# A deformable convolution on one core: the ninth bilinear weight is placed as 1 less the other eight, and offset loads put the tap outermost

## The chip, the cores and the metric

The kernel runs on 1 core of one Trainium2 chip. The metric is device time in microseconds (us) of one execution, as the median of several runs. Traces come from a profiled execution of the same program; times in them are counted from the start of its span. Engines are PE (TensorE, matmuls), DVE (VectorE), ACT (ScalarE), POOL (GpSimd) and SP (SyncE, which here only issues transfers). A name with a q behind it, as SPq, is the engine's sequencer, which issues DMAs. The core has 16 DMA engines.

## The reference, cut to what matters

The input x has 8 images of 32 channels, 112 x 112 pixels, float32. Two residual blocks follow each other: a normalised convolution with batch norm, and then a deformable convolution on the normalised result.

```
x = x + clip(leaky(batchnorm(conv1x1(conv3x3(groupnorm(x))))))
v = groupnorm(x)
offset = conv3x3(v, w_off) + b_off              # 18 numbers a pixel: dy, dx for nine taps
for each tap k = (ki, kj):
    py = row - 1 + ki + offset[2k];  px = column - 1 + kj + offset[2k + 1]
    sample_k = bilinear(v, py, px)              # zero outside the image
x = x + sum over k of w[:, :, k] . sample_k + b
```

Where an offset is at most 1 in size, the sample of a tap is a sum over the 3 x 3 pixels around the tap's place. The weight of a pixel is a product of one of three numbers in y and one of three in x: relu(-o), 1 - |o| and relu(o). The three add up to 1, and so do the nine products. Samples that reach farther are done by separate code at the end.

## The kernel before

Images are handled in two groups of four, with 4 x 32 = 128 channels in the partitions. The first half of the program does the first convolution, the statistics and the residual, then the convolution for the offsets in chunks of eight rows (NCH = 14 a group): POOL mixes lines (L680), PE convolves (L1330), DVE and ACT combine, SP stores (store_offsets). Offsets go to a scratch in DRAM, l_scratch, laid out by row, tap and kind. The normalised images go to g_scratch by two large DMAs of ACT, one a group; that of group 0 (g1_stored[0]) must end before POOL mixes lines of group 1 and before the memory of group 0 is used for other things.

The second half is the loop over 29 units (DU) of two steps each (HALVES), 58 steps. A unit covers eight rows of lines of a group, a step one half of the width. For a unit:

- SP loads the offsets into o_back, 72 partitions of line, pair and tap, by four DMAs (load_offsets, L503). The outermost dimension on the DRAM side is the pair, of 2; in SBUF it is 18 partitions.
- ACT makes the three numbers of each offset (L815, reach); the first such instruction of a unit waits for its offsets. POOL completes the middle one (L710) and multiplies all nine products for each of four images (weigh, L721) into `weight`.
- SP stores the products to w_scratch, one DMA an image and half, eight in all (store_weights, L513). Runs of 60 numbers are written from 72 partitions, nine runs a partition.
- SP loads them back, by step, into `rows` (load_rows, L523): four DMAs, each to 18 partitions (nine weights of two line pairs) of one of four quarters of 32 partitions.
- PE places the weights (place_hats, L1370): three jobs a step, in which a table of 0 and 1 (place_sb) of 18 rows is multiplied by `rows`, so that each weight stands at its pixel of a window of 4 x 8. ACT (L837) and DVE (L1164) copy the result out; the next job needs both copies. PE also turns windows (L1355), samples (L1382) and convolves (L1392) in each step.

SP works in program order. For a unit (serve) that order is: wait until all weights of the next unit are stored (weights_stored, L530); wait for the step's placings and load the next rows (next_rows, L534); load the residual x1 (L539) and a strip of pixels (L496); two images' weight stores; wait for the other step's placings and load the next rows; the offsets for a later unit; the other two images' weight stores; the store of the result (L557). The offsets loaded are those that ACT asks for in its next step. One ACT instruction of L815 follows each of its copies of L837.

The memory of `rows`, `weight` and others lies in `images`, where group 0 was, and the names in the trace say images for them.

Of the kernel before, what the change touches and what calls it, by code (L numbers as in the profile page):

```python
# [33 lines left out]
P = 128  # L34
B, C, H, W = 8, 32, 112, 112
TAPS = 9
IB = P // C
# [11 lines left out]
UP = IB * CH  # L49
NJ = 3  # L50
JJ = NJ * NJ
COLS = TAPS * BS * BS


LY, LX = 2, 6
# [3 lines left out]
NW = 10  # L59
HALVES = -(-(W + LY) // (LX * NW))  # L60
PART = NW * LX
# [78 lines left out]
def build(nc, x, wbin, w1x1, params, woff, wdef, ident, spread, place,  # L140
          inside, diag, select, pixel, firsts, from_end, out):
    with ExitStack() as ctx:
# [9 lines left out]
        def scratch(name, shape, dt=F32):  # L152
            return nc.dram_tensor(name, shape, dt, kind="Internal").ap()
# [3 lines left out]
        g1_dram = scratch("g1_scratch", (P, (RU * DU + NJ - 1) * PITCH + BESIDE))  # L157
        o_dram = scratch("o_scratch", (UNITS, UP, SN))
        l_dram = scratch("l_scratch", (1, BLANKS * P * BLANK))
        w_dram = scratch("w_scratch", (HALVES * DU, IB, JJ, OBACK * PART))  # L160

        images = sb("images", [P, FULL])
        kernels = sb("kernels", [P, (TAPS + 3) * (P + UP)])
# [42 lines left out]
            return flat.rearrange(f"p ({' '.join(names)}) -> p {' '.join(names)}", **dict(zip(names, shape)))  # L206

        hats = instead(P, IB * NW * SLOTS)
        rows = instead(P, 2, NPAIR, TAPS * PART)
        weight = instead(OBACK, IB, NJ, NJ, BOTH)  # L210
        above = instead(P, HALVES, TAPS, LY * PART)
        taken[0] = LEN
# [94 lines left out]
        weight_ready = sem("weight_ready")  # L307
        weight_stored = [sem(f"weight_stored{b}") for b in range(IB)]
        rows_landed = sem("rows_landed")
        strip_landed = both("strip_landed")  # L310
        window_ready = sem("window_ready")
        x1_landed = both("x1_landed")
# [113 lines left out]
        def _(sp):  # L426
# [71 lines left out]
            def load_offsets(unit, a):  # L498
                src = l_dram[0:1, bass.ds(unit * RU * OROW, RU * OROW)]
                for q in range(2):  # L500
                    for ly in range(LY):
                        own, first = (q * LY + ly) * NPAIR * TAPS, (q * NPAIR * LY + ly) * TAPS
                        sp.dma_start(o_back[own:own + NPAIR * TAPS, a, 0:OBLK], bass.AP(  # L503
                            tensor=src.tensor, offset=src.offset + first * OBLK,
                            ap=[[LY * OROW, NPAIR], [OBLK, TAPS], [1, OBLK]])).then_inc(offsets_in[a], 16)

            def store_weights(unit, images_of):
                own = w_dram[bass.ds(unit * HALVES, HALVES), :, :, :]
                for b in images_of:
                    sp.wait_ge(weight_ready, IB * unit + b + 1)  # L510
                    sp.sem_inc(waits_over, 1)
                    for h in range(HALVES):
                        sp.dma_start(own[h, b, :, :].rearrange("j (p n) -> p j n", n=PART),  # L513
                                     weight[:, b, :, :, h * PART:(h + 1) * PART].rearrange(
                                         "p y x n -> p (y x) n")).then_inc(weight_stored[b], 16)

            by_line = w_dram.rearrange("t b j (q l n) -> t b (j q) l n", q=2, l=LY)

            def load_rows(t):
                for e in range(2):  # L520
                    for ly in range(LY):
                        first = (e * LY + ly) * C
                        sp.dma_start(rows[first:first + JJ * 2, :, :, :].rearrange("p b q n -> p b (q n)"),  # L523
                                     by_line[bass.ds(t, 1), 2 * e:2 * e + 2, :, ly, :].rearrange(
                                         "o b m n -> (o m) b n")).then_inc(rows_landed, 16)

# [64 lines left out]
            for n in range(NCH):  # L591
                store_offsets(NCH + n, n % 2)
                if n == SOON:
                    store_weights(0, range(IB))
                    weights_stored(0)
                    load_rows(0)
                    load_offsets(2, 0)
            sp.wait_ge(g1_stored[1], 16)
# [54 lines left out]
        def _(pool):  # L653
# [69 lines left out]
                        some(flat, b * BOTH, (step, NJ), (0, NJ), (1, BOTH)), ALU.mult).then_inc(weight_ready, 1)  # L723

            pool.wait_ge(g1_stored[0], 16)
            for n in range(NCH):
                mix_lines(1, G - 1, n, n % 2, n == NCH - 1)
                if n == 1:
                    complement(0, reaches[1])
                elif 2 <= n < 2 + IB:  # L730
                    weigh(0, reaches[1], [n - 2], True)
                elif n == 2 + IB:
                    cut(0, 0, 0, True)
                elif n == SOON:
                    complement(1, reaches[1])
                elif SOON < n <= SOON + IB:
                    weigh(1, reaches[1], [n - SOON - 1])
# [572 lines left out]
        def _(pe):  # L1310
# [48 lines left out]
            def place_hats(j):  # L1359

                for k in range(2):
                    for q in range(NPAIR):
                        for e in range(2):
                            for ly in range(LY):
                                first, lx = (e * LY + ly) * C, 2 * j + k
                                r, c = slice(first, first + JJ * 2), slice(q * 2 * Q, (q + 1) * 2 * Q)
                                moving = some(rows[r, 0, q, lx * NW:], 0,
                                              (NPAIR * TAPS * PART, 2), (PART, TAPS), (1, NW))
                                dst = some(ps[c, e * LY + ly, :], k, (2 * NW * TAPS, 2), (2, TAPS), (2 * TAPS, NW))
                                mm = pe.matmul(dst, place_sb[r, lx, :], moving, start=True, stop=True)  # L1370
                mm.then_inc(place_done, 1)
# [126 lines left out]
def constants():  # L1498

    p = np.arange(P)  # L1500
    ident = np.eye(P, dtype=np.float32)
    spread = (p[:, None] % C == p[None, :] % C).astype(np.float32) / IB

    place = np.zeros((2, LY, C, LX, 2, WY, WX), np.float32)
    for lx, ly, jy, jx, quad in itertools.product(range(LX), range(LY), range(NJ), range(NJ), range(2)):
        place[:, ly, (jy * NJ + jx) * 2 + quad, lx, quad, ly + jy, lx + jx] = 1

    kinds = np.arange(UP)
    k, yx, b = kinds // (2 * IB), kinds // IB % 2, kinds % IB
    r, c = np.meshgrid(np.arange(BS), np.arange(BS), indexing="ij")  # L1510
    inside = np.where(yx[:, None, None] == 0, r + k[:, None, None] // NJ - 1, c + k[:, None, None] % NJ - 1)
    diag = (np.arange(IB * TAPS) == (b * TAPS + k)[:, None]).astype(np.float32)
    select = np.zeros((UP, 2, P), np.float32)
    select[kinds, yx] = 1
    steps = np.arange(2 * SPAN) - SPAN
    pixel = np.stack([steps - (p[:GN] // GX)[:, None], steps - (p[:GN] % GX)[:, None]], axis=1)

    first = np.clip(BS * np.arange(STRIPS) + FRAME - (1 + NEAR), 0, H + 2 * FRAME - NEAR_Y * GY)
    first_y = np.concatenate([FRAME + GY * np.arange(GIY), (first[:, None] + GY * np.arange(NEAR_Y)).ravel(),
                              np.zeros(GIY)])  # L1520
    first_x = np.concatenate([FRAME + GX * np.arange(GIX), first, np.zeros(GIX)])
    firsts = np.concatenate([first_y, first_x]).astype(np.int32)[None]
    return (ident, spread, place.reshape(P, LX, 2 * Q), inside.astype(np.float32), diag, select,
            pixel.astype(np.float32), firsts, np.arange(UNITS * BX, 0, -1, dtype=np.float32)[None])
# [34 lines left out]
```

## Time and profile before

| | |
|---|---|
| runs, us | 1602.0, 1604.51, 1603.31; median 1603.31 |
| the profiled execution, us | 1612.89, with a span of 1611.1 |
| mean granted clock of PE | 0.916 |
| PE busy | 1298.0 us, 81% |
| DVE busy | 925.7 us, 57% |
| POOL busy | 680.6 us, 42% |
| ACT busy | 580.9 us, 36% |
| queue of SP and ACT (hardware_dynamic) | 226,450 packets, 186.93 MB, 50.2% of 16 engines' span |

Busy shares are means over stages with different limits, so the stages are read one by one: first the chain of work that ended last, then who waited for whom, then one unit of the loop in order of time. A wait is listed with the one that ended it. A DMA has two times: how long its engine's sequencer took to issue it, and how long it took until it landed.

### The profile page before, as it was taken

To read this page: it belongs to the slowest core of one execution; us is meant where nothing else is said; L and a number is where in the kernel's file an instruction comes from. 1 tells how busy PE (TensorE), PEld (TensorE's weight loads), DVE (VectorE), ACT (ScalarE), POOL (GpSimd) and SP (SyncE) were. 2 spreads that over 40 slices of the span, in tenths; PEclk is the share of its full clock that TensorE was granted. 3 is DMA by queue.
4 is the path that set the end of the run, shared out by engine and by line. 5 is a ranking of instruction groups with operands and counts; after the bars stand their busy time and mean duration, and the time that the engine had idled before them with its cause. 6 is when DMAs were issued, how large, how long until landed. Compare 5 with 4: busy or idle time off the path is not lost.

```text
span 1611.1 us, 71586 instructions
## 1 busy us (share of the span) xinstructions
PE 1298.0 (81%) x30612; PEld 796.9 (49%) x30613; DVE 925.7 (57%) x1215; ACT 580.9 (36%) x755; POOL 680.6 (42%) x510
## 2 busy tenths in 40 slices
PE   0899999409995997688888888988988888889932
PEld 0455455203331332356666666666666666656711
DVE  4556654576763542456656665666656656666752
ACT  1000000131110220355555555555555555554411
POOL 3545454107643756043454454454354354444000
PEclk9999999759997999689989999999999989999965
DMA  9900000174556228556767666767667767668300
GB/s 251 340 0 0 0 0 0 58 267 132 156 168 228 61 65 247 104 104 145 144 139 149 142 136 142 143 140 150 138 135 152 141 134 153 140 137 159 89 12 7
DMA packets 227595, 201.73 MB, mean 125 GB/s; under 512 B 182804, under 2 KB 202350, under 8 KB 227314
## 3 DMA queue, kind: packets, MB, share of 16 engines
q1 hardware_dynamic: 226450, 186.93, 50.2%
q10 hardware_dynamic: 528, 13.70, 2.0%
q0 software_dynamic: 592, 0.83, 0.2%
q8 instruction: 8, 0.13, 0.0%
q14 instruction: 17, 0.14, 0.0%
HBM read 101.90 MB, written 99.52 MB: 125 GB/s over the span
## 4 chain that ended last, share of the span: by engine, by line
PE 46%; DMA 25%; SPq 17%; issue 6%; DVE 4%; ACT 1%; POOL 1%; ACTq 1%; DVEq 0%; POOLq 0%
PE ps L1330 29%; DMA images<-w_scratch 9%; DMA w_scratch<-images 8%; SPq L513 7%; PE ps L1392 6%; PE ps L1370 6%; SPq L503 4%; SPq L523 4%; PE ps L1382 2%; DMA o_back<-l_scratch 2%; DMA early<-in_x 2%; DMA l_scratch<-mixing 1%; DMA images<-in_x 1%; DMA g_scratch<-images 1%; PE ps L1355 1%
## 5 line engine op out<-in xcount | busy, mean ns | idle before, releaser
L1330 PE MATMUL ps<-mixing,kernels 128*128 128x448 f32 (+1 forms) x1344 | 519.5, 550 | 120.3 <-POOL mixing L680 114.3
L1330 PEld LDWEIGHTS ps<-mixing,kernels 128*128 128x128 f32 (+1 forms) x1344 | 227.2, 170 | 411.4 <-issue 283.4
L680 POOL TENSOR_TENSOR mixing<-images 128x560 f32 (+1 forms) x224 | 273.8, 1253 | 300.3 <-PE ps L1330 130.1
L1382 PE MATMUL ps<-images,early 32*32 32x108 f32 x18560 | 281.1, 273 | 17.5 <-issue 7.0
L703 POOL COPY windows<-strips 128x640 f32<-128x640 f32 x116 | 81.4, 733 | 492.9 <-PE ps L1355 492.9
L1382 PEld LDWEIGHTS ps<-images,early 32*32 32x32 f32 x18560 | 241.2, 106 | 71.2 <-issue 59.8
L1164 DVE COPY images<-ps 128x720 f32<-128x720 f32 x177 | 160.7, 908 | 194.9 <-PE ps L1370 193.9
L1392 PE MATMUL ps<-images,w 64*64 64x224 f32 x4176 | 257.6, 379 | 0.0
L1370 PE MATMUL ps<-images,place_sb 18*64 18x180 f32 x5664 | 161.9, 337 | 99.2 <-ACT images L837 55.6
L1159 DVE COPY images<-ps 128x648 f32<-128x648 f32 x174 | 157.9, 908 | 109.2 <-PE ps L1382 103.1
L782 ACT ACTIVATE early<-ps,chan 128x448 f32<-128x448 f32 (+1 forms) x56 | 35.3, 631 | 474.7 <-PE ps L1330 455.9
L832 ACT COPY images<-ps 128x648 f32<-128x648 f32 x174 | 133.7, 769 | 188.3 <-PE ps L1382 185.8
L987 DVE TENSOR_TENSOR early<-early,ps 128x448 f32<-128x448 f32 (+1 forms) x112 | 64.4, 615 | 231.0 <-PE ps L1330 231.0
L1392 PEld LDWEIGHTS ps<-images,w 64*64 64x64 f32 x4176 | 149.6, 139 | 79.3 <-issue 47.8
L1370 PEld LDWEIGHTS ps<-images,place_sb 18*64 18x64 f32 x5664 | 102.2, 136 | 153.0 <-issue 152.9
L837 ACT COPY images<-ps 128x720 f32<-128x720 f32 x177 | 143.0, 808 | 93.4 <-PE ps L1370 91.0
L721 POOL TENSOR_TENSOR images<-reached 72x1080 f32<-72x1080 f32 x60 | 148.3, 2490 | 14.5 <-DMA w_scratch<-images 11.1
L721 POOL TENSOR_TENSOR images<-mixing 72x1080 f32<-72x1080 f32 x56 | 138.3, 2490 | 3.7 <-POOL mixing L710 3.7
L951 DVE BATCH_NORM_STATS2 stats<-images (+1 forms) x168 | 95.7, 618 | 30.4 <-DMA images<-in_x 17.3
L815 ACT ACTIVATE reached<-o_back 72x480 f32<-72x480 f32 x90 | 96.7, 1085 | 38.5 <-DMA o_back<-l_scratch 32.3
L815 ACT ACTIVATE mixing<-o_back 72x480 f32<-72x480 f32 x84 | 90.7, 1085 | 34.6 <-DMA o_back<-l_scratch 29.1
L1355 PE MATMUL ps<-ident_sb,windows 128*128 128x128 f32 x590 | 76.6, 277 | 5.5 <-issue 2.6
(103 smaller groups left out, 724.2 us busy)
## 6 DMA issues: line engine op xcount, KB each, us to landing
w_scratch<-images SPq DMA_DIRECT2D x232, 151.9 KB
images<-w_scratch SPq DMA_DIRECT2D x232, 151.9 KB
strips<-g_scratch SPq DMA_DIRECT2D x29, 581.0 KB, 7.0
kernels<-x_scratch SPq DMA_DIRECT2D x58, 232.0 KB, 6.4
x_scratch<-images SPq DMA_DIRECT2D x28, 464.0 KB, 2.8
images<-in_x SPq DMA_DIRECT2D x8, 1568.0 KB, 15.1
early<-in_x SPq DMA_DIRECT2D x28, 448.0 KB, 3.8
out<-mixing SPq DMA_DIRECT2D x55, 224.0 KB, 3.8
```

The costliest lines, as they stand in the source:

```text
L513: sp.dma_start(own[h, b, :, :].rearrange("j (p n) -> p j n", n=PART), weight[:, b, :, :, h * PART:(h + 1) * PART].rearrange("p y x n -> p ...
L680: nc.gpsimd.tensor_tensor(mixed[:, a, i, :].rearrange("p (r x) -> p r x", r=LINES), lines(images, g, n, one), lines(images, g, n, other), ...
L721: nc.gpsimd.tensor_tensor(weight[:, b, :, :, :], some(flat, (IB + b) * BOTH, (0, NJ), (step, NJ), (1, BOTH)), some(flat, b * BOTH, (step, ...
L815: nc.scalar.activation(dst, src, kind, scale=scale).then_inc(reach_ready, 1)
L832: nc.scalar.copy(dst, src).then_inc(samp_act, 1)
L837: nc.scalar.copy(dst, src).then_inc(hats_act, 1)
L1159: nc.vector.tensor_copy(dst, src).then_inc(samp_dve, 1)
L1164: nc.vector.tensor_copy(dst, src).then_inc(hats_dve, 1)
L1330: mm = pe.matmul(conv_ps[a][0:m, i, :], kernel, mixed[:, a, i, ky * W // 2:ky * W // 2 + HALFC], start=(ky == 0), stop=(ky == 2))
L1370: mm = pe.matmul(dst, place_sb[r, lx, :], moving, start=True, stop=True)
L1382: mm = pe.matmul(dst, turned[q, w, c], hats[q, at:at + SLOTS], start=True, stop=True)
L1392: mm = pe.matmul(ps[c, 6 + q, 0:acc_n], w3[r, k, :], some(sampled[r, :], k * LINE + (half * HALF + ky) * PART + kx, (PART, HALF), (1, HALF ...
```

## The change

The store and the load leave out the ninth weight: w_scratch has eight (SENT) in place of nine, a store writes eight runs a partition, and a row load goes to 16 partitions in place of 18. The two partitions of the ninth weight hold 1.0: POOL fills all of `rows` with it once, ahead of the mixing of group 1, and SP waits for that (ones_set) before the first row load. In the table of place_sb, each of the eight weights gets a further entry, -1 at the place of the ninth, and the row of ones has 1 there. The matmuls keep 18 rows.

The offset loads name the tap first and the pair second on the DRAM side, so the outermost dimension is 9 instead of 2; the partitions of o_back then go by tap and pair, and with them the order inside `rows`, whose view and the matmul's access follow.

```diff
+SENT = JJ - 1
-        w_dram = scratch("w_scratch", (HALVES * DU, IB, JJ, OBACK * PART))
+        w_dram = scratch("w_scratch", (HALVES * DU, IB, SENT, OBACK * PART))
-        rows = instead(P, 2, NPAIR, TAPS * PART)
+        rows = instead(P, 2, TAPS, NPAIR * PART)
...
-                            ap=[[LY * OROW, NPAIR], [OBLK, TAPS], [1, OBLK]])).then_inc(offsets_in[a], 16)
+                            ap=[[OBLK, TAPS], [LY * OROW, NPAIR], [1, OBLK]])).then_inc(offsets_in[a], 16)
...
-                                         "p y x n -> p (y x) n")).then_inc(weight_stored[b], 16)
+                                         "p y x n -> p (y x) n")[:, 0:SENT, :]).then_inc(weight_stored[b], 16)
...
-                        sp.dma_start(rows[first:first + JJ * 2, :, :, :].rearrange("p b q n -> p b (q n)"),
+                        sp.dma_start(rows[first:first + SENT * 2, :, :, :].rearrange("p b t n -> p b (t n)"),
...
                     weights_stored(0)
+                    sp.wait_ge(ones_set, 1)
                     load_rows(0)
...
             pool.wait_ge(g1_stored[0], 16)
+            nc.gpsimd.memset(rows.rearrange("p b t n -> p (b t n)"), 1.0).then_inc(ones_set, 1)
             for n in range(NCH):
                 mix_lines(1, G - 1, n, n % 2, n == NCH - 1)
...
-                                moving = some(rows[r, 0, q, lx * NW:], 0,
-                                              (NPAIR * TAPS * PART, 2), (PART, TAPS), (1, NW))
+                                moving = some(rows[r, 0, 0, q * PART + lx * NW:], 0,
+                                              (TAPS * NPAIR * PART, 2), (NPAIR * PART, TAPS), (1, NW))
...
         place[:, ly, (jy * NJ + jx) * 2 + quad, lx, quad, ly + jy, lx + jx] = 1
+        if jy * NJ + jx < SENT:
+            place[:, ly, (jy * NJ + jx) * 2 + quad, lx, quad, ly + NJ - 1, lx + NJ - 1] = -1
```

## Rows read from the trace of the kernel before

**Rows 1.** The page: its span, and the shares of the chain by engine.

```profile
span 1611.1 us, 71586 instructions
...
PE 46%; DMA 25%; SPq 17%; issue 6%; DVE 4%; ACT 1%; POOL 1%; ACTq 1%; DVEq 0%; POOLq 0%
```

**Rows 2.** Waits of all engines: who waited for whom, us, times, longest.

```profile
PE ps L1370 <- ACT images L837: 55.6, 25, 2.8
PE ps L1370 <- DMA images<-w_scratch: 41.2, 40, 5.8
ACT reached L815 <- DMA o_back<-l_scratch: 32.3, 11, 3.4
ACT mixing L815 <- DMA o_back<-l_scratch: 29.1, 11, 3.0
```

**Rows 3.** Waits of SP's queue, from 704 to 1455 us.

```profile
SPq L530 <- DMA w_scratch<-images: 41.2, 26, 2.3
```

**Rows 4.** Timeline of SP, 905 to 943: start, us, line, what, count.

```profile
905.78 1.78 SPq L523 DMA_DIRECT2D images<-w_scratch  x4
...
918.43 1.75 SPq L523 DMA_DIRECT2D images<-w_scratch  x4
920.55 3.25 SPq L503 DMA_DIRECT2D o_back<-l_scratch  x4
924.13 7.13 SPq L513 DMA_DIRECT2D w_scratch<-images  x4
...
935.67 1.77 SPq L523 DMA_DIRECT2D images<-w_scratch  x4
```

**Rows 5.** Timeline of SP: row loads of the first and last regular unit.

```profile
696.61 1.02 SPq L523 DMA_DIRECT2D images<-w_scratch  x3
...
1447.64 1.41 SPq L523 DMA_DIRECT2D images<-w_scratch  x4
```

**Rows 6.** Stretches: us; PE, PEld, DVE, ACT, POOL busy; clock, DMA share, GB/s.

```profile
1513.00:1515.00 2.00, 1.81 (x145) 1.53 (x144) 2.00 (x3) 0.71 (x1) 0.00 (x0) 1.00 0.57 151
...
928.20:929.20 1.00, 1.00 (x44) 0.58 (x36) 1.00 (x1) 0.00 (x0) 0.73 (x2) 1.00 0.12 48
...
671.00:673.00 2.00, 2.00 (x132) 1.78 (x121) 1.97 (x2) 2.00 (x3) 0.00 (x0) 0.50 1.07 139
```

**Rows 7.** DMA issues: what, count, KB each, us to landing where known.

```profile
images<-w_scratch SPq DMA_DIRECT2D x232, 151.9 KB
...
o_back<-l_scratch SPq DMA_DIRECT2D x116, 65.2 KB
...
g_scratch<-images ACTq DMA_DIRECT2D x1, 6728.0 KB, 22.8
```

**Rows 8.** The chain in order of time: start, us, what (a DMA until it landed).

```profile
623.44 22.41 DMA l_scratch<-mixing
...
677.72 11.48 DMA images<-w_scratch
...
923.17 7.69 DMA o_back<-l_scratch
```

**Rows 9.** Timeline of PE and of ACT, 912 to 944; in brackets the wait before.

```profile
913.07 0.87 PE L1370 MATMUL ps<-images,place_sb 18*64 18x180 f32 x32 [1.94 <-DMA images<-w_scratch]
...
926.25 0.87 PE L1370 MATMUL ps<-images,place_sb 18*64 18x180 f32 x32
...
932.93 1.51 PE L1370 MATMUL ps<-images,place_sb 18*64 18x180 f32 x32 [2.41 <-ACT images L837]
...
931.05 1.07 ACT L815 ACTIVATE reached<-o_back 72x480 f32<-72x480 f32 x1 [3.02 <-DMA o_back<-l_scratch]
```

**Rows 10.** POOL: a fill at the start, and the first mixing of group 1.

```profile
L654 POOL MEMSET mixing<- 128x1500 f32 x1 | 1.3, 1348 | 0.3 <-POOLq L1552 0.3
...
512.79 8.76 POOL L680 TENSOR_TENSOR mixing<-images 128x560 f32<-128x560 f32 x8 [22.10 <-DMA g_scratch<-images]
```

**Rows 11.** Timeline of PE near the end of the loop: first placings of two steps.

```profile
1518.63 0.86 PE L1370 MATMUL ps<-images,place_sb 18*64 18x180 f32 x32
...
1530.80 0.87 PE L1370 MATMUL ps<-images,place_sb 18*64 18x180 f32 x32
```

**Rows 12.** Weight stores: issue time, ns, least, median and most; first and last.

```profile
L513 SPq DMA_DIRECT2D w_scratch<-images x232: 312/1547/4652, 602.8 to 1491.7; - x116
```

More of the change, by code:

```diff
@@ L309, in build @@
         rows_landed = sem("rows_landed")
+        ones_set = sem("ones_set")
         strip_landed = both("strip_landed")
```

## Prediction

> **What bounds the kernel now.** Read the split by engine first: TensorE is busy 81% of the span, yet the chain that ended last runs through PE for only 46%, through DMA for 25% and through the DMA-issuing sequencer of SP for 17% [rows 1]. So a loop of transfers paces a PE that has little left to wait with. The list of waits says where: PE waits 55.6 us in 25 pieces for ACT's copy of placed hats (L837) and 41.2 us in 40 pieces for the row load; ACT itself waits 32.3 + 29.1 us for the offsets [rows 2]. SP, in the main loop, waits 41.2 us in 26 pieces for the weights to be stored [rows 3]. All of this is in the loop over 29 units of two steps each.
>
> Now one unit in order of time. SP issues the row loads of one step at 905.78, those of the next at 918.43, directly behind them the four offset loads (920.55) and four weight stores (924.13), and only when these stores have landed the row loads of the next unit, at 935.67 [rows 4]. That is 29.89 us; from the first regular unit (696.61) to the last (1447.64) it is 25 units in 751.0 us, 30.04 us each [rows 4, 5]. The reader is to see that the load at 935.67 ends a queue that began at 918.43.
>
> How fast does that queue move? Where only rows flow, the 16 DMA engines are busy 0.57 of the time and move 151 GB/s; where only offsets flow, 0.12 and 48 GB/s; where only weights are stored, 139 GB/s [rows 6]. Shares of 9/16 = 0.56 and 2/16 = 0.125: a row load (18 outermost rows) uses nine engines, an offset load (two outermost groups) two. Sizes are 151.9 and 65.2 KB of 1,024 bytes [rows 7]. Four offset loads hold their two engines 4 x 66.8 kB / 48 GB/s = 5.6 us; four stores take 4 x 155.5 / 139 = 4.5 us. The last offset load lands at 923.17 + 7.69 = 930.86 [rows 8], so rows were gone by about 925.3; 930.9 + 4.5 = 935.4, and SP goes on at 935.67. The sum closes: **the two engines with all the offsets hold back the stores behind them, and the stores hold back the next rows**. The same late offsets stop ACT: it waits 3.02 us until 931.05, and PE's third placing starts at 932.93 after 2.41 us of idleness instead of close behind the second [rows 9]. After it PE's clock is down: that placing takes 1.51 us where the one at 926.25 took 0.87 [rows 9].
>
> The Trainium skill ("DMA: Bandwidth & Descriptors", Why a DMA increments its semaphore by 16 and not by 1) has a DMA of SP run on the largest number up to 16 that divides the slowest dimensions of both sides. That gives 2 and 9 for the old shapes, as the shares show, and 9 and 16 for the new.
>
> **The change part by part.**
>
> Offset loads, nine outermost groups instead of two, over the same bytes. If nine engines each kept the 24 GB/s that two show, 267 kB take 1.2 us; at the rate that nine engines have in the row loads (151 GB/s) 1.8 us. I take 2.0, nearer the row loads, because the destination is again 18 neighbouring partitions. The queue is shorter by 3.6 us (3.4 to 4.4).
>
> Weight stores, eight of nine weights: 4 x 138.2 / 139 = 4.0 us instead of 4.5, so -0.5 us behind the offsets. The stores of the other half of the unit also shrink; they lie ahead of the odd step's rows, where PE's own work ends at the same time (926.25 is reached without a wait [rows 9]), so I count nothing.
>
> Row loads, 16 partitions instead of 18, on 16 engines instead of nine. Bytes: -11%. If engines were the limit, the 4 x 155.5 / 151 = 4.1 us would become 4.1 x 9/16 = 2.3. But each of the nine engines moves 151 / 9 = 17 GB/s where each of two moved 24: something shared already slows them, so more engines on the same destination should gain little. I take 0, with a bound of -1.8 us, and on the other side an unknown growth (a rival below). The Trainium skill ("SBUF — State Buffer", Door 1: The DMA port swizzle) is against a gain too: by it four neighbouring partitions share one DMA port of 27.2 GB/s, and 16 partitions reach four ports. An estimate from that page is 138.2 / 109 = 1.27 us per load, 5.1 us for four, the same bytes per port as before. The trace's 151 GB/s lies near the 136 that the rule allows one load of 18 partitions. By the rule the sum stays as it is, by free engines it is the first rival's.
>
> SP's issuing: an offset load takes SP about 0.8 us (3.25 for four [rows 4]), a row load 0.44. With shorter lists per engine about 0.3 us less each, 1.3 us in all; the queue is later than SP there, so nothing on the path.
>
> The ninth weight: PE multiplies the same 18 partitions by a table with -1 in it, with the same shapes. 0. POOL still computes all nine products. 0. The fill with 1.0 on POOL is 2,160 elements; 1,500 took 1,348 ns [rows 10], so 1.9 us. It stands between the end of the store of group 0 and the first mixing, while POOL has just waited 22.10 us for that store [rows 10] and PE waits on POOL: +1.9 us on the path in full. SP's new wait for it stands in the ninth of the 14 chunks that follow: 0.
>
> Sum for a unit, from the row load at 918.43. Rows gone at 925.3, offsets at 927.3, stores at 931.3, and between 0.3 and 1.2 us until SP issues (the stores' tail on twelve engines instead of two is the unknown): 931.6 to 932.5. PE's side: the offsets land near 927.6, before ACT asks for them at 928.03 (931.05 less its wait of 3.02 [rows 9]), so the stall goes, and the placing that starts at 926.25 is done as fast as that of the step before, 918.43 - 913.07 = 5.36 us until SP issues [rows 4, 9]: 931.6. Both sides come out together; **what is late next is the row load itself**, some 7.3 us from issue to PE (905.78 to 913.07 [rows 4, 9]), while PE's own work after the placings takes 12.17 - 5.36 = 6.8 in a quiet step [rows 11]. I take 932.5 instead of 935.67: -3.2 us a unit, 25 units: -80 us.
>
> Before the loop: the first step's rows land 11.48 us after the last issue and a store of offsets 22.41 us [rows 8], both behind offset loads on the two engines. The rows gain 3.6 + 1.0 (eight stores), about -4.5 us (0 to -5.7). The store shares its engines with the 6,728 KB store of group 1 [rows 7], which doesn't change: -1.5 (0 to -4).
>
> Sum: -80 + 1.9 - 4.5 - 1.5 = -84 us. The profiled execution took 1612.89 us, its span 1611.1 [rows 1], the median of three runs is 1603.31; I take the difference as it is from the median: 1519, **forecast 1520 us**. With -2.4 to -4.1 a unit its own range is 1493 to 1545.
>
> **The rivals.**
>
> *Engines did limit the rows.* For it: nine of 16 engines were used. Against it: 17 GB/s an engine beside 24. Then rows arrive some 2 us earlier and PE is the bound: 13.18 us for one step (913.07 to 926.25, no wait) and 12.17 for the other (1518.63 to 1530.80, where nothing is stored) [rows 9, 11], 25.35 a unit, -4.6: -115 and the prologue, 1485 us. The rule "Use all 16 engines" of the Trainium skill ("DMA: Bandwidth & Descriptors", Rules for kernel authors) points this way.
>
> *SP's issuing of the stores becomes the bound.* The four take SP 7.13 us (924.13 [rows 4]). If that is the stores' own pace and not the queue ahead of them, only the 1.3 us of the offset issues come off: -33 us and the prologue, 1567. Against it: one store's issue takes between 0.31 and 4.65 us, 1.55 at the median [rows 12], and the same instruction varies so only if it waits for room in the queue.
>
> *The loads keep their engines.* If the new order doesn't spread the offsets, the stores' 0.5 us remain: -12 us, 1591, or no change.
>
> *Slower: rows crowd.* Sixteen engines write into the same few partitions, and the rows then lie ahead of the unit's other loads (x1 and the strip) on every engine; before, seven engines were free of rows. A row load is waited for twice a unit. If four go from about 4.1 to 5.7 us, 1.6 us more twice, the 3.2 us are eaten; beyond that it is slower. At +2.5 us: 2 x 2.5 - 3.2 = +1.8 a unit, +45: about 1645. For it: the drop from 24 to 17 GB/s an engine. Against it: the total still rose from 48 to 151.
>
> **How the numbers follow.** Forecast 0.57, engines-limit 0.17, SP-bound 0.14, no spread 0.05, crowding 0.07. The range takes in the first three, 1485 and 1567 with some room: 1475 to 1575. Faster by over 0.2% (about what a measurement can tell from no change): the first three and a little of the fourth, 0.90; same 0.03; slower 0.07.
>
> **What would show it.** In the changed profile, with offsets alone in flight, the DMA share should be above 0.12; ACT's wait for offsets and PE's wait for L837 should be nearly gone; the row load that follows the stores should come 26.4 to 27.6 us after the one a unit before; PE's wait for rows should stay or grow, as it is next in line. Rows that land in about 5 us from issue instead of 7 mean the first rival, four stores still at 7 us of SP the second. I am wrong if the offsets' stall goes and the unit stays near 30 us.

## The result, and the profile after

The changed kernel takes 1491.47 us at the median of four runs (1488.39 to 1493.82) beside 1602.65 us for the kernel before in the runs beside it (1601.98 to 1604.51): a ratio of 0.930, interval 0.928 to 0.932, or 111 us less. The forecast was 1520 us, range 1475 to 1575. The sign was right; the gain was 1.3 times what the sum gave. The profiled execution took 1491.62 us, its mean granted clock was 0.937 (0.916 before).

The page of the changed kernel, its span, its chain by engine, and one group of instructions (busy us, mean ns, idle time before):

```profile
span 1489.8 us, 71586 instructions
PE 47%; DMA 22%; SPq 15%; issue 8%; DVE 5%; ACT 1%; POOL 1%; ACTq 1%; DVEq 1%; POOLq 0%
L820 ACT ACTIVATE reached<-o_back 72x480 f32<-72x480 f32 x90 | 97.5, 1095 | 0.0
```

These answer to [rows 1, 2]. The transfers' part of the chain went from 25% to 22%, SP's from 17% to 15%. ACT's wait for the offsets (32.3 us on this line before) is 0.0.

PE's list of waits (us in total, times, longest), the one entry of the placing that is left:

```profile
PE ps L1375 <- DMA images<-w_scratch: 24.8, 27, 2.0
```

Before, PE waited 41.2 us here for rows and 55.6 us for ACT's copy [rows 2]. The second is out of the list, and the first is smaller, not larger. SP's own waits from 687 to 1335, the loop:

```profile
SPq L537 <- PE ps L1375: 60.4, 26, 13.1
SPq L533 <- DMA w_scratch<-images: 52.0, 32, 2.7
```

SP waits once a unit for the placings. For the stored weights it waits 52.0 us in 32 pieces, up to 2.7 us each; this is the wait of [rows 3], 41.2 us then. In a loop that is 108 us shorter, SP still stands at the stores. One unit on SP (start, duration, what it issues), the same place as [rows 4]:

```profile
893.66 1.93 SPq L526 DMA_DIRECT2D images<-w_scratch  x4
...
898.42 5.32 SPq L516 DMA_DIRECT2D w_scratch<-images  x4
905.82 1.91 SPq L526 DMA_DIRECT2D images<-w_scratch  x4
908.10 3.80 SPq L506 DMA_DIRECT2D o_back<-l_scratch  x4
912.24 2.28 SPq L516 DMA_DIRECT2D w_scratch<-images  x4
...
919.39 1.94 SPq L526 DMA_DIRECT2D images<-w_scratch  x4
```

From the unit's first row load to its second it is 12.16 us (12.65 before), from the second to the next unit's first 13.57 us (17.24 before). The four stores behind the offsets take SP 2.28 us where they took 7.13. PE in the same stretch, three of its placings (in brackets the wait before):

```profile
900.45 0.87 PE L1375 MATMUL ps<-images,place_sb 18*64 18x180 f32 x32 [0.66 <-DMA images<-w_scratch]
...
913.15 0.87 PE L1375 MATMUL ps<-images,place_sb 18*64 18x180 f32 x32 [0.27 <-DMA images<-w_scratch]
...
917.36 0.87 PE L1375 MATMUL ps<-images,place_sb 18*64 18x180 f32 x32
```

The last of the three is the third placing of the step whose rows were issued at 905.82. It follows without a wait and takes 0.87 us; before, it had waited 2.41 us and then took 1.51 [rows 9]. The wait for rows is 0.66 and 0.27 us, 1.94 in [rows 9].

The whole loop, first and last regular unit on SP, against [rows 5]:

```profile
687.16 1.72 SPq L526 DMA_DIRECT2D images<-w_scratch  x4
...
1329.92 1.75 SPq L526 DMA_DIRECT2D images<-w_scratch  x4
```

That is 642.76 us for 25 units, 25.71 each, beside 30.04. So the spans differ by 121.3 us: 9.45 ahead of the loop (696.61 to 687.16), 108.3 in it (751.03 to 642.76), 3.6 behind it. The profiled execution of the kernel before lay 10 us above its median, hence 111 by the medians.

The chain of the changed kernel, 880 to 945: the long pieces of transfers, one of PE and one of SP (start, us):

```profile
888.40 4.84 DMA w_scratch<-images
...
895.26 5.06 DMA images<-w_scratch
...
900.45 0.87 PE ps L1375 x32
...
908.10 0.88 SPq L506
...
913.93 5.07 DMA w_scratch<-images
...
921.00 4.87 DMA images<-w_scratch
```

From one piece of stores (888.40) to the next (913.93) is one unit, so the chain goes round once a unit: stores land, SP loads rows, PE does its three placings, and SP then issues the second row load, the offsets and the next stores in a line. The second row load is issued when PE's placings end, the first when the stores have landed. The transfer of the offsets is no longer a piece of the chain (7.69 us in [rows 8]), but SP's issuing of them is (L506): on the page it has 6% of the span, where it had 4% before.

### The profile page after: what moved, and what is told of

It is laid out like the page before. It is cut to its first block, busy times and chain, and to the rows that moved or that the text cites. A ratio compares the mean times of both kernels' runs of the same rounds, so it can differ in the third digit from the quotient of the medians.

```text
span 1489.8 us, 71586 instructions
## 1 busy us (share of the span) xinstructions
PE 1253.4 (84%) x30612; PEld 774.4 (52%) x30613; DVE 921.2 (62%) x1215; ACT 583.6 (39%) x755; POOL 685.3 (46%) x511
## 4 chain that ended last, share of the span: by engine, by line
PE 47%; DMA 22%; SPq 15%; issue 8%; DVE 5%; ACT 1%; POOL 1%; ACTq 1%; DVEq 1%; POOLq 0%
PE ps L1335 31%; DMA w_scratch<-images 9%; DMA images<-w_scratch 9%; PE ps L1397 6%; PE ps L1375 6%; SPq L506 6%; SPq L526 4%; SPq L516 2%; PE ps L1387 2%; DMA early<-in_x 2%; DMA l_scratch<-mixing 1%; DMA images<-in_x 1%; PE ps L1360 1%; SPq L436 1%; POOL mixing L684 1%
## 5 line engine op out<-in xcount | busy, mean ns | idle before, releaser
L1387 PE MATMUL ps<-images,early 32*32 32x108 f32 x18560 | 261.3, 264 | 16.7 <-DVE mixing L1198 8.1
L1387 PEld LDWEIGHTS ps<-images,early 32*32 32x32 f32 x18560 | 229.3, 103 | 58.8 <-issue 51.3
L1397 PE MATMUL ps<-images,w 64*64 64x224 f32 x4176 | 242.3, 361 | 0.0
L1397 PEld LDWEIGHTS ps<-images,w 64*64 64x64 f32 x4176 | 143.4, 133 | 73.1 <-issue 45.7
L1375 PE MATMUL ps<-images,place_sb 18*64 18x180 f32 x5664 | 157.2, 329 | 27.5 <-DMA images<-w_scratch 24.8
L725 POOL TENSOR_TENSOR images<-reached 72x1080 f32<-72x1080 f32 x60 | 148.8, 2499 | 13.5 <-DMA w_scratch<-images 10.1
L1375 PEld LDWEIGHTS ps<-images,place_sb 18*64 18x64 f32 x5664 | 98.6, 133 | 79.6 <-issue 79.5
## 6 DMA issues: line engine op xcount, KB each, us to landing
w_scratch<-images SPq DMA_DIRECT2D x232, 135.0 KB
images<-w_scratch SPq DMA_DIRECT2D x232, 135.0 KB
```

The costliest lines, as they stand in the source:

```text
L725: nc.gpsimd.tensor_tensor(weight[:, b, :, :, :], some(flat, (IB + b) * BOTH, (0, NJ), (step, NJ), (1, BOTH)), some(flat, b * BOTH, (step, ...
L1387: mm = pe.matmul(dst, turned[q, w, c], hats[q, at:at + SLOTS], start=True, stop=True)
L1397: mm = pe.matmul(ps[c, 6 + q, 0:acc_n], w3[r, k, :], some(sampled[r, :], k * LINE + (half * HALF + ky) * PART + kx, (PART, HALF), (1, HALF ...
```

## The experiments

Each kernel starts from the changed one (line numbers are its own) unless the text says otherwise. "Unit" is the time from the first regular row load to the last, divided by 25, as above.

| kernel | median us | ratio to before (interval) | unit us |
|---|---|---|---|
| before | 1602.65 | 1 | 30.04 |
| the change | 1491.47 | 0.930 (0.928 to 0.932) | 25.71 |
| e1 offsets alone | 1540.96 | 0.961 (0.957 to 0.964) | 27.70 |
| e2 ninth weight and rows alone | 1557.29 | 0.971 (0.968 to 0.974) | 28.12 |
| e4 nine weights stored | 1517.18 | 0.947 (0.942 to 0.951) | 26.66 |
| e9 rows alternate | 1471.32 | 0.917 (0.914 to 0.920) | 24.97 |
| e11 nine engines, alternate | 1508.30 | 0.939 (0.936 to 0.942) | 26.53 |
| e10 three edits | 1465.67 | 0.913 (0.911 to 0.916) | 24.69 |

### The two halves of the change apart

**e1: the offset loads alone.** All nine weights are stored and loaded, nothing is filled with 1, and the table has no -1 in it:

```
-SENT = JJ - 1
+SENT = JJ
...
-                    sp.wait_ge(ones_set, 1)
...
-            nc.gpsimd.memset(rows.rearrange("p b t n -> p (b t n)"), 1.0).then_inc(ones_set, 1)
```

> Only the offset loads are changed (tap outermost, with the order in rows that follows from it); nine weights are stored and loaded to 18 partitions, and nothing is filled. Theory of the prediction: the two engines with all the offsets held ACT and the stores; this part alone is worth about 3 us in each of 25 units and some 5 us before the loop, so 1515 to 1530 us, and ACT's wait for offsets and PE's wait for its copy are gone. The rest of the measured gain (to 1491) would then belong to the ninth weight. Rival: the offsets explain the whole gain, and the smaller stores and loads are hidden: 1488 to 1500.

Measured 1540.96 us, above the range that was expected. Its first and last regular row load, and its wait for rows:

```profile
687.71 1.38 SPq L526 DMA_DIRECT2D images<-w_scratch  x4
...
1380.18 1.43 SPq L526 DMA_DIRECT2D images<-w_scratch  x4
```

```profile
PE ps L1373 <- DMA images<-w_scratch: 64.2, 51, 6.5
```

The unit is 692.47 / 25 = 27.70, 2.34 us less than before. The wait for the offsets is gone and the wait for rows grows from 41.2 to 64.2 us: here the prediction's "what is late next is the row load" holds word for word.

**e2: the ninth weight alone.** The offset loads and the order of `rows` go back to what they were:

```
-        rows = instead(P, 2, TAPS, NPAIR * PART)
+        rows = instead(P, 2, NPAIR, TAPS * PART)
...
-                            ap=[[OBLK, TAPS], [LY * OROW, NPAIR], [1, OBLK]])).then_inc(offsets_in[a], 16)
+                            ap=[[LY * OROW, NPAIR], [OBLK, TAPS], [1, OBLK]])).then_inc(offsets_in[a], 16)
```

> Only the ninth weight is changed (eight stored and loaded to 16 partitions, the fill with 1.0, the table); offsets keep two outermost groups. Theory of the prediction: stores give 0.5 us a unit, row loads 0 to 0.5 us twice, the offsets' stall stays: 1567 to 1592 us, with PE's wait for ACT's copy near 50 us as before. Rival (sixteen engines make the row loads much faster, as in the prediction's first rival): 1545 or less.

Measured 1557.29 us, more of a gain than was expected. Its loop and its waits:

```profile
694.07 1.72 SPq L526 DMA_DIRECT2D images<-w_scratch  x4
...
1397.01 1.75 SPq L526 DMA_DIRECT2D images<-w_scratch  x4
```

```profile
PE ps L1375 <- ACT images L842: 52.7, 25, 2.5
```

The unit is 702.94 / 25 = 28.12, 1.92 us less. The offsets are still late (52.7 us behind ACT), so this half of the change works on something else: rows and stores. The two halves add up, 2.34 + 1.92 = 4.26 of the 4.33 measured together.

**e4: all nine weights stored, eight loaded.** This splits e2's half into stores and rows; the loads' view of w_scratch leaves the ninth out:

```
-        w_dram = scratch("w_scratch", (HALVES * DU, IB, SENT, OBACK * PART))
+        w_dram = scratch("w_scratch", (HALVES * DU, IB, JJ, OBACK * PART))
...
-                                         "p y x n -> p (y x) n")[:, 0:SENT, :]).then_inc(weight_stored[b], 16)
+                                         "p y x n -> p (y x) n")).then_inc(weight_stored[b], 16)
```

> The changed kernel, but all nine weights are stored as before; eight are loaded. It separates the stores' size from the row loads. Theory of the prediction: stores are half a microsecond longer in each unit, on the path: +10 to +15 us, 1501 to 1507. Rival (the stores also hold up the rows of the odd step, the 1.1 us a unit that the prediction missed): +25 to +35 us, 1517 to 1527. Second rival (stores are hidden now): 1489 to 1494.

```profile
689.40 1.72 SPq L526 DMA_DIRECT2D images<-w_scratch  x4
...
1356.02 1.76 SPq L526 DMA_DIRECT2D images<-w_scratch  x4
```

Above are the first and last row load of e4: 666.62 / 25 = 26.66 us. In the mean the smaller stores are worth 26.66 - 25.71 = 0.95 us a unit, some 26 us in the time, and the row loads 27.70 - 26.66 = 1.04. SP's timeline shows in which half of a unit this lies. The first half goes from the unit's first row load to its second, the second half on to the next unit's first; the offsets are in the second. Medians of the 25 units, us:

| kernel | first half | second half |
|---|---|---|
| before | 12.64 | 17.29 |
| e1 | 12.61 | 14.75 |
| e4 | 12.16 | 14.11 |
| the change | 12.11 | 13.57 |

The smaller stores take 0.54 us off the second half and leave the first as it was. The rest of the 0.95 lies in four of e4's 25 first halves, of 13.61 to 15.14 us. One of them on PE (in brackets the wait before), and the whole of it in the windows view (columns as in [rows 6]):

```profile
748.59 0.87 PE L1375 MATMUL ps<-images,place_sb 18*64 18x180 f32 x32 [1.75 <-DMA images<-w_scratch]
...
750.95 1.50 PE L1375 MATMUL ps<-images,place_sb 18*64 18x180 f32 x32
```

```profile
741.78:756.63 14.85, 12.91 (x438) 8.87 (x418) 7.27 (x10) 6.89 (x10) 6.91 (x5) 0.79 0.86 152
```

PE waits 1.75 us for rows, then its clock falls from 2.4 to 1.2 GHz (0.79 is the mean of the stretch), and a placing takes 1.50 us instead of 0.87. In the other three PE had waited 1.60 to 1.76 us. In the loop of the change (690 to 1330) the granted clock is 1.00. So e4's time lies close to that of the rival in which the stores hold up the odd step's rows, but not for its reason: the first halves of e4 are not longer as a rule, and a few of them run at the lower clock.

**e6: the fill later.** The fill moves behind the second mixing of group 1:

```
-            nc.gpsimd.memset(rows.rearrange("p b t n -> p (b t n)"), 1.0).then_inc(ones_set, 1)
...
                 if n == 1:
+                    nc.gpsimd.memset(rows.rearrange("p b t n -> p (b t n)"), 1.0).then_inc(ones_set, 1)
```

> The changed kernel with the fill of rows moved behind the second mixing of group 1, where POOL waits for PE anyway. Theory of the prediction: the fill's 1.9 us were on the path in full, so 1489 to 1490 us. Rival: PE was not held by it, or POOL's later work is: 1491 to 1494.

Measured 1487.95 us, ratio 0.929 (0.926 to 0.932). The interval overlaps that of the change, so the times don't resolve it. The trace does for the start of group 1. POOL in the change, with the fill ahead of the first mixing:

```profile
513.86 1.90 POOL L730 MEMSET images<- 128x2160 f32 x1 [20.96 <-DMA g_scratch<-images]
```

PE's first matmul of group 1 in the change:

```profile
516.90 13.37 PE L1335 MATMUL ps<-mixing,kernels 128*72 128x448 f32 x31 [16.52 <-POOL mixing L684]
```

and in e6:

```profile
514.92 11.38 PE L1335 MATMUL ps<-mixing,kernels 128*72 128x448 f32 x22 [14.82 <-POOL mixing L684]
```

The fill took the 1.90 us that were forecast, and PE started 1.98 us sooner without it. Whether all of that reaches the end stays open.

### Do the engines limit the row loads?

**e3a and e3b: eight and sixteen engines for the same bytes.** Each row load is cut into two, one for each image; e3a also pads the scratch rows, so that the two sides split as 8 by 2 and not as 16. e3b, in short:

```
+                        for b in range(2):
+                            sp.dma_start(rows[first:first + SENT * 2, b, :, :].rearrange("p t n -> p (t n)"),
+                                         by_line[bass.ds(t, 1), 2 * e + b, :, ly, :].rearrange(
+                                             "o m n -> (o m) n")).then_inc(rows_landed, 16)
```

e3a has the same loop, `PAD = 60`, and a source of `ap=[[w_row, SENT], [LY * w_line, 2], [1, w_line]]`.

> The changed kernel with each row load split by line pair of images into two (eight loads a step instead of four), each with eight outermost groups, so that it should run on eight engines; the scratch has 60 unused numbers a row for that. To be read against the same split on sixteen engines. Theory of the prediction (something that the engines share limits the row loads, so their number matters little): within 10 us of that run. Rival (the engines limit them): a row load is 1.5 us or more longer twice a unit, so 60 us or more slower than that run.

> The changed kernel with each row load split in two (eight loads a step), each with sixteen outermost partitions: the control for eight engines. SP issues four more loads of about 0.45 us a step; if these come before the last data are due anyway (a load of a step moves for about 4 us), 1491 to 1515; if every issue delays the landing, +1.8 us twice a unit: about 1580.

Measured 1745.80 us (ratio 1.088, 1.086 to 1.091) for eight and 1552.78 us (0.968, 0.961 to 0.974) for sixteen. That looks like a verdict for the engines, and isn't. The row loads' issue on SP in e3a (shortest, median and longest ns, first and last start):

```profile
L530 SPq DMA_DIRECT2D images<-w_scratch x464: 686/709/1044, 614.6 to 1645.7; - x155
```

and in e3b:

```profile
L527 SPq DMA_DIRECT2D images<-w_scratch x464: 323/328/1252, 614.7 to 1456.9; - x155
```

One issue takes SP 709 ns in the padded form and 328 in the other at the median; eight of them are 5.7 and 2.6 us of issuing, where the change has four. So SP's issuing moved along with the number of engines, and PE's mean granted clock did too (0.870 and 0.910); the pair is inconclusive. The control itself came out between its two expectations, 61 us above the change. What the pair shows is that an issue's cost depends on the shape.

**e9: the same four loads in another order.** Four of a step go to partitions 0, 32, 64, 96 in turn; with the two loops swapped the order is 0, 64, 32, 96:

```
-                for e in range(2):
-                    for ly in range(LY):
+                for ly in range(LY):
+                    for e in range(2):
```

> The changed kernel with the four row loads issued in another order: partitions 0, 64, 32, 96 instead of 0, 32, 64, 96. Nothing else moves. Theory A (loads to neighbouring quarters of 32 partitions share the way into SBUF and loads 64 apart do not, so alternating ones overlap): rows land up to 1 us earlier, -10 to -25 us, 1466 to 1481. Theory B (what limits the row loads is on the DRAM side or in the engines): no change, 1488 to 1494.

Measured 1471.32 us, 20 us less than the change, with the same bytes, the same shapes and the same sixteen engines. Its loop and its chain:

```profile
684.14 1.67 SPq L526 DMA_DIRECT2D images<-w_scratch  x3
...
1308.49 1.75 SPq L526 DMA_DIRECT2D images<-w_scratch  x4
```

```profile
885.33 4.50 DMA images<-w_scratch
```

The unit is 624.35 / 25 = 24.97. The rows of the unit's first load land 4.50 us after the last issue, where the change had 5.06. Late in the loop no weights are stored and no offsets loaded. A stretch there that starts 2.1 us after SP issued the first of four row loads, at the same place of the program (us, busy PE, PEld, DVE, ACT, POOL, granted clock, DMA share, GB/s), in the kernel before:

```profile
1513.80:1515.30 1.50, 1.31 (x107) 1.07 (x100) 1.31 (x2) 0.71 (x1) 0.00 (x0) 1.00 0.56 112
```

in the change:

```profile
1393.00:1394.50 1.50, 1.31 (x108) 1.07 (x99) 1.32 (x2) 0.71 (x1) 0.00 (x0) 1.00 1.00 115
```

and in e9:

```profile
1371.50:1373.00 1.50, 1.31 (x108) 1.07 (x100) 1.28 (x2) 0.71 (x1) 0.00 (x0) 1.00 1.09 135
```

SP issues the store of the result 0.6 us into each of the three. At this place nine engines (a share of 0.56) move 112 GB/s, sixteen that are busy all the time 115, and with the other order 135. The 151 of [rows 6] belongs to a stretch that starts earlier in the load. The rate varies within a load, so these stretches compare orders and don't give the rate of a whole load: over 2.5 us from near the first data on the change moves 164 GB/s (1391.90 to 1394.40) and e9 175 (1370.40 to 1372.90). That busy engines wait for something that neighbouring loads share is an inference. The order of sources changes with the loops as well; no run kept the one and changed the other, so that it is the destination is the likelier reading and not proven.

**e11: nine engines, alternating.** e1 with the two loops swapped:

```
-SENT = JJ - 1
+SENT = JJ
...
-                for e in range(2):
-                    for ly in range(LY):
+                for ly in range(LY):
+                    for e in range(2):
```

> The kernel with the offset loads alone changed (nine weights, 18 partitions, so nine engines for a row load), with the four row loads issued in alternating order (partitions 0, 64, 32, 96). It asks whether nine engines had anything to spare. Theory A (what limits a row load is the way into neighbouring partitions, not the number of engines): alternating helps nine engines as it helped sixteen, rows land 0.3 to 1 us earlier, -10 to -25 us against the 1541 us of the same kernel in the old order, 1516 to 1531. Theory B (nine engines are the limit): no change, 1537 to 1545.

Measured 1508.30 us, 32 us less than e1, unit 26.53 us instead of 27.70. The order alone takes more off than e4's sixteen engines and eight loaded weights do (24 us, 1517.18). So nine engines weren't at their limit. What sixteen engines add beyond the fewer bytes no run separates, as both changed together.

### Can the offsets be taken off the path altogether?

**e5, e7: the offsets in the other half of the unit.** Their block moves ahead of the strip's load, where SP waits anyway (e7 also has e6's edit):

```
+                if more >= 4:
+                    sp.wait_ge(reach_ready, HALVES * NJ * (unit + 3))
+                    sp.sem_inc(waits_over, 1)
+                    load_offsets(unit + 4, a)
```

> The changed kernel with the offset loads issued by SP ahead of the first two images' weight stores of a unit instead of behind the second row load. In the changed kernel's trace SP issues row loads, offsets (3.6 us) and stores one after the other, and the next row load waits 5 us for the last store. Theory: this line of issues now sets the unit; with the offsets out of it stores land 3.6 us earlier, the next row load waits for PE's placings alone and comes about 1.0 us earlier: -15 to -28 us, 1463 to 1477. Rival: the offsets delay the stores ahead of the second row load and that load itself (SP has about 2 us to spare there): no gain or a loss, 1490 to 1510.

> The offsets issued earlier and the fill moved, together. If both theories hold: 1461 to 1475 us. If the parts only add, it is the sum of the two differences measured apart.

Measured 1508.30 us (0.940, 0.937 to 0.942) and 1507.39 (0.940, 0.937 to 0.942): 17 and 16 us more than the change. SP in e5:

```profile
899.18 1.92 SPq L526 DMA_DIRECT2D images<-w_scratch  x4
...
903.23 3.77 SPq L506 DMA_DIRECT2D o_back<-l_scratch  x4
...
908.09 3.54 SPq L516 DMA_DIRECT2D w_scratch<-images  x4
911.97 2.12 SPq L526 DMA_DIRECT2D images<-w_scratch  x4
```

The stores now start 8.91 us after the row load instead of 4.76, and the next row load comes after 12.79 us instead of 12.16. That half of the unit had no room either: the offsets stand ahead of stores in both places.

**e8: the offsets behind the stores.** The same block moves from ahead of the second group of stores to the head of `serve`, and so behind these stores and the output, ahead of the next unit's wait for stored weights:

```
             def serve(unit, a, more, g=None):
+                if more >= 4:
+                    sp.wait_ge(reach_ready, HALVES * NJ * (unit + 3))
+                    sp.sem_inc(waits_over, 1)
+                    load_offsets(unit + 4, a)
```

> The changed kernel with the offset loads issued at the head of a unit's work on SP, ahead of the wait for the stored weights, where SP stands idle for about 2 us. The stores that the next rows wait for are then issued 3.7 us earlier, and nothing new stands between the unit's two row loads. Theory (the changed kernel's unit is set by row loads, offsets and stores issued in a line): the first row load comes right after PE's placings, 1.0 to 1.1 us a unit earlier than now: -22 to -28 us, 1463 to 1470. Rival (the row load is slowed by offsets in flight before it, as where they stood ahead of the second row load): 1485 to 1505.

Measured 1496.14 us (0.933, 0.930 to 0.935): no gain. The time is in the rival's range, but rows aren't slowed: in e8's chain they land 4.99 us after their last issue (897.50), 5.06 in the change. SP in e8, from a unit's second row load on:

```profile
881.84 1.91 SPq L526 DMA_DIRECT2D images<-w_scratch  x4
884.08 4.40 SPq L516 DMA_DIRECT2D w_scratch<-images  x4
888.83 1.70 SPq L560 DMA_DIRECT2D out<-mixing  x2
891.28 3.87 SPq L506 DMA_DIRECT2D o_back<-l_scratch  x4
895.91 1.92 SPq L526 DMA_DIRECT2D images<-w_scratch  x4
```

The stores are issued by 888.48, but the next row load comes at 895.91, 14.07 us after the last, because SP first issues its way through output and offsets: 1.91 + 4.40 + 1.70 + 3.87 = 11.88 us of issuing in a line. Where the queue is not, SP itself is the bound.

**e10: alternate rows as in e9, offsets as in e8, fill as in e6.** The part that e6 and e8 have not shown above:

```
-                for e in range(2):
-                    for ly in range(LY):
+                for ly in range(LY):
+                    for e in range(2):
...
-                if more >= 4:
-                    sp.wait_ge(reach_ready, HALVES * NJ * (unit + 3))
-                    sp.sem_inc(waits_over, 1)
-                    load_offsets(unit + 4, a)
```

> Offsets at the head of the unit, row loads in alternating order and the fill moved, together. A unit cannot fall below PE's own time between row loads, about 24.75 us (two placings of 5.07 and 7.4 and 7.2 us of other work) instead of 25.71: at most -24 us from the loop and -3.5 from the fill, 1464 to 1470. If alternating brings nothing: 1462 to 1470 from the other two. If the offsets' new place brings nothing either: 1485 to 1490.

Measured 1465.67 us, 137 us less than before, and the best of all: 26 us below the change. Against e9 alone (1471.32) it is 6 us, of which the fill may be some 3.5 (e6); the intervals of e9 and e10 overlap. PE's wait for rows is 5.1 us (24.8 in the change, 10.1 in e9), and SP's wait for the stored weights, from 690 to 1300, is nearly gone:

```profile
PE ps L1375 <- DMA images<-w_scratch: 5.1, 13, 0.6
```

```profile
SPq L533 <- DMA w_scratch<-images: 2.6, 2, 2.3
```

SP now waits for PE's placings (51.0 us in 28 pieces there), and the unit of 24.69 us is about the 24.75 that was estimated for PE's own work.

## Why the prediction held in its sign and range, and where it missed

The main step held. The offsets on two engines held back stores and rows; spread over nine, the stall of ACT is 0.0 us, PE's wait behind it is gone, and the half of the unit behind the second row load is 13.57 us where 14.1 was forecast. By the halves in the table of e4, the offsets alone take 2.54 us off that half (e1), where their terms came to about 2.7, and the smaller stores 0.54 where 0.5 was counted. "So I count nothing", for the stores of the other half, held as well (0.05). That the stores' term fits is in part luck: where its 139 GB/s was read, the DMA share is 1.07 [rows 6], more than the twelve of 16 engines that the prediction has for stores, so that only stores were moving there is not shown.

The term that was mis-sized is "Row loads: I take 0". From e1 to e4 they give 0.45 us in the first half and 0.64 in the second, 1.09 us a unit, within the bound of 1.8 each. In 25 units that is 27 us, of the 28.5 by which 1520 us was too much. Two smaller misses nearly cancel: 5.4 us more than forecast ahead of the loop, and 4 us less from the offsets (0.16 us a unit). Each kernel's halves are of one profiled execution, so the sum closes no closer than that. The rows of the unit's first load reach PE 6.79 us after the issue instead of 7.29 (893.66 to 900.45, 905.78 to 913.07). The sizes are 135.0 KB for 151.9 [rows 7]; 11% of the prediction's 4.1 us of four loads is 0.45, an estimate that twice a unit comes to 0.9. So the fewer bytes could explain most of it, but the number of engines changed along with them. The reason given for 0 (nine engines are not at their limit) is borne out by e11. Its figure of 17 GB/s an engine rests on the 151 GB/s; in the later stretch shown for e9, nine engines move 112.

So PE's wait for rows did not "stay or grow": it fell from 41.2 to 24.8 us (in the loop from 34.3 to 22.1). It grew in e1, where bytes stayed. The unit of 25.71 us lies below the 26.4 to 27.6 that were named. The size of an issue:

```profile
images<-w_scratch SPq DMA_DIRECT2D x232, 135.0 KB
```

Ahead of the loop the forecast was -4.1 us with the fill in it; 9.45 came. Two pieces of the chain there answer to [rows 8]:

```profile
622.20 19.93 DMA l_scratch<-mixing
671.80 5.78 DMA images<-w_scratch
```

The first rows land after 5.78 us instead of 11.48, the whole of the bound of 5.7 where 4.5 was taken; the store of the offsets takes 2.48 us less, where 1.5 was taken. The rest was not taken apart.

SP's issuing of the offsets was to fall by 0.3 us each and to lie off the path. It rose, four from 3.25 us to 3.80, and it lies on the chain in the change (L506 above) as in e8.

The rivals. "Engines did limit the rows" gave 1485 us, closest to the time, and its 25.35 us a unit is nearly what came, but by another sum: rows were not 2 us sooner but 0.5, and of the 4.2 us by which the medians of the two halves shrink, offsets gave 2.54 and stores 0.54. With e11, nine engines weren't the limit. A time near a rival's is no evidence for its cause. "SP-bound stores" fell with the 2.28 us of the four stores. "No spread" fell with e1. "Rows crowd" asked for rows that land later, and they land 0.5 us sooner.

On the shared way the Trainium skill ("SBUF — State Buffer", Door 1: The DMA port swizzle) says that partitions 32 apart use the same ports and those 64 apart others. The trace agrees in part with its 109 GB/s for 16 partitions: the change moves 115 GB/s in the stretch shown for e9, and 164 over the first 2.5 us. The gain of e9 is in its direction; that both orders differ for this reason alone no run here shows.

A stretch of the change behind the rows and ahead of the stores' first data, in which by SP's order the offsets flow alone, in the windows view (columns as above):

```profile
886.60:887.40 0.80, 0.80 (x9) 0.74 (x7) 0.61 (x1) 0.49 (x1) 0.00 (x0) 1.00 0.58 158
```

The share is 0.58, about nine engines of 16, where 0.12 was seen before [rows 6], as the forecast asked. The stretch is short, and its 158 GB/s is near the 151 that the forecast leaned on.

## What to carry to other kernels

Look for the transfer with few outermost rows, and count what stands behind it in the queue: here that was 2.54 us a unit. When the bytes of a load shrink, count the bytes even where its engines are not the limit. When several loads go to different partitions, try their order before their number of engines: here a swap of two loops was worth 20 us. Before a mean over a loop is divided among causes, look whether a few of its turns ran at a lower clock.

## What the runs showed that was not expected

- At the same place of the program sixteen busy engines moved 115 GB/s and nine moved 112: a share of 1.00 is not a rate.
- The order of four equal loads changed the rate in that stretch from 115 to 135 GB/s and the time by 20 us (e9), with nine engines by 32 us (e11).
- The time that SP needs to issue a load depends on its shape: 328 ns where both sides split alike and 709 ns where one side splits as 8 by 2 (e3a, e3b).
- In e4, waits of PE for rows of 1.60 to 1.76 us were followed by the lower clock in four of 25 units; this made 0.4 of its 0.95 us a unit.
